# Self-loop edges counted per node in the setup, four gathers per tile in place of five, six gather buffers in place of three

**Profiler page.** How to read it: one execution, slowest core, us unless ns; L and a number is a source line. 1 busy time by engine, 2 the same in 40 slices (tenths; PEclk the granted TensorE clock), 3 DMA queues, 4 the chain that set the end, 5 groups by cost and what they waited for, 6 DMA issues and landing times.

```text
span 9383.3 us, 311202 instructions
## 1 busy us (share of the span) xinstructions
PE 7002.6 (75%) x128691; PEld 5978.8 (64%) x128692; DVE 7411.2 (79%) x16871; ACT 2629.0 (28%) x6519; POOL 5105.8 (54%) x4469
## 2 busy tenths in 40 slices
PE   3666666668888887887777777756578777748988
PEld 2333333348877887887777676655567766637887
DVE  7888888869988997887888766555567766668998
ACT  0000000013333332333555433311133322224443
POOL 0000000026667776776666588777778867755554
PEclk8887787879999999999999888877888888869999
DMA  3211111147777777777666777777777777748888
GB/s 87 66 46 46 46 47 51 46 130 205 203 209 205 208 207 205 206 203 209 179 176 179 201 211 211 216 217 203 222 214 205 206 225 212 209 117 228 225 225 193
DMA packets 1186021, 1618.18 MB, mean 172 GB/s; under 512 B 421509, under 2 KB 864808, under 8 KB 1181691
## 3 DMA queue, kind: packets, MB, share of 16 engines
q1 hardware_dynamic: 916698, 898.54, 35.7%
q10 hardware_dynamic: 126656, 482.46, 15.0%
q0 software_dynamic: 141280, 217.70, 11.4%
HBM read 1034.03 MB, written 564.09 MB: 170 GB/s over the span
## 4 chain that ended last, share of the span: by engine, by line
issue 32%; DVE 23%; PE 18%; POOL 14%; DMA 7%; DVEq 5%; ACT 1%; SPq 0%; ACTq 0%; POOLq 0%
POOL work L910 14%; DMA work<-node_rows,work 5%; DVE work L1916 4%; DVE work L1891 4%; PE ps_agg L1142 3%; DVE hs L1882 2%; PE ps_pair L1089 2%; PE ps_gate L1186 2%; DVE work L1872 2%; PE ps_agg L1120 1%; PE ps_agg L1122 1%; PE ps_agg L1121 1%; DVE work L1911 1%; DVEq L1898 1%; PE ps_gate L1188 1%
## 5 line engine op out<-in xcount | busy, mean ns | idle before, releaser
L910 POOL DMA_INDIRECT work<-node_rows,work x4410 | 5049.1, 1145 | 2197.8 <-issue 1408.1
L1142 PE MATMUL ps_agg<-work 128*128 128x64 bf16 (+1 forms) x29400 | 1152.6, 197 | 769.4 <-DMA work<-node_rows,work 693.7
L1120 PE MATMUL ps_agg<-work 120*128 120x64 bf16 (+1 forms) x12544 | 1433.2, 201 | 249.4 <-DVE work L1916 241.0
L1142 PEld LDWEIGHTS ps_agg<-work 128*128 128x128 bf16 x29400 | 1039.1, 101 | 825.0 <-issue 753.1
L1121 PE MATMUL ps_agg<-work 120*128 120x64 bf16 x12544 | 1426.9, 201 | 17.6 <-issue 17.3
L1122 PE MATMUL ps_agg<-work 120*128 120x64 bf16 x12544 | 1427.2, 201 | 11.1 <-issue 11.1
L1120 PEld LDWEIGHTS ps_agg<-work 120*128 120x128 bf16 x12544 | 1240.8, 104 | 287.2 <-issue 286.0
L1121 PEld LDWEIGHTS ps_agg<-work 120*128 120x128 bf16 x12544 | 1228.8, 104 | 27.0 <-issue 13.9
L1122 PEld LDWEIGHTS ps_agg<-work 120*128 120x128 bf16 x12544 | 1223.6, 103 | 9.7 <-issue 9.4
L1089 PE MATMUL ps_pair<-rows_now,work 128*128 128x64 bf16 x26112 | 1040.8, 200 | 133.7 <-DMA work<-src_onehots 55.3
L1911 DVE TENSOR_TENSOR work<-work 120x1024 f32<-120x1024 f32 x784 | 955.6, 1219 | 188.1 <-DMA work<-bounce_f 187.7
(11 more groups left out here) (323 smaller groups left out, 12115.4 us busy)
## 6 DMA issues: line engine op xcount, KB each, us to landing
bounce_f<-work ACTq DMA_DIRECT2D x816, 480.0 KB
work<-bounce_f SPq DMA_DIRECT2D x784, 480.0 KB
work<-src_onehots SPq DMA_DIRECT2D x918, 256.0 KB
bounce<-work ACTq DMA_DIRECT2D x102, 727.5 KB
work<-bounce SPq DMA_DIRECT2D x98, 727.5 KB
work<-node_rows,work POOLq DMA_INDIRECT x4410
work<-grid_vals SPq DMA_DIRECT2D x49, 960.0 KB, 5.0
node_rows<-stage SPq DMA_DIRECT2D x686, 48.0 KB
```

Source lines behind the costliest of these rows:

```text
L910: pool.indirect_dma_start(out=ring[:, at.slot3() * LB + b, 0:3 * H], out_offset=None, in_=table_of(at.p), in_offset=bass.IndirectOffsetOnA ...
L1120: mm(acc[:, to:to + n], hot, low[at.two()][0:ROWS, b, 0:n], start=b == 0, stop=False)
L1142: last = mm(acc[:, k * TYPE_W:k * TYPE_W + n], hot, ring[:, u * LB + b, x * H:x * H + n], start=False, stop=end and p < P_GIN1 and k == K ...
```

**Timings so far.**

| | before |
|---|---|
| median of 3 runs | 9373.61 us (9371.31 to 9383.71) |
| the profiled execution | 9385.09 us, span 9383.3 us |
| PE busy | 7002.6 us (75%) |
| VectorE (DVE) busy | 7411.2 us (79%) |
| ScalarE (ACT) busy | 2629.0 us (28%) |
| GpSimd (POOL) busy | 5105.8 us (54%), 5049.1 of it in 4410 gathers |
| gathers' DMA queue | 217.70 MB, 11.4% of the 16 DMA engines' span |

**Task.**

```python
def step(feat, _):                                   # gated graph layer, 4 steps
    transformed = jnp.einsum('nd,khd->knh', feat, W) + b[:, None, :]
    msgs = transformed[etypes, src]
    a = jax.ops.segment_sum(msgs, dst, num_segments=num_nodes)
    return (_gru_cell(a, feat, w_ih, w_hh, b_ih, b_hh), None)
...
def _gin_conv(x, src, dst, Wa, ba, Wb, bb):          # twice
    agg = jax.ops.segment_sum(x[src], dst, num_segments=x.shape[0])
    return jax.nn.relu((x + agg) @ Wa + ba) @ Wb + bb
...
def _gcn_conv(x, W, b, edge_index, n_nodes):
    loops = jnp.arange(n_nodes, dtype=edge_index.dtype)
    src, dst = jnp.concatenate([edge_index[0], loops]), jnp.concatenate([edge_index[1], loops])
    ...
    msg = (x @ W)[src] * norm[:, None]
    return jax.ops.segment_sum(msg, dst, num_segments=n_nodes) + b
...
msg = feat[src] * weight[:, None]                    # SAGE
neigh_sum = jax.ops.segment_sum(msg, dst, num_segments=n)
```

**Patch.** A self-loop no longer enters the grid or the list of leftovers. The setup marks an edge whose source is its destination; GpSimd, idle there before, makes a sixth small record per tile for it, with the number of self-loops of each type per node, and the sum of their weights and their number plus one. This record is placed by the same matmuls as the others. The leftovers are then held in four batches of 128, so each tile has four gathers. In each pass VectorE adds the node's own row times that number or weight when it takes the tile's sums; in the middle passes this takes in the node's own term too, and the three matmuls with the identity go. Gathers have six buffers of a tile. The core of the diff:

```diff
-LB = 5
+LB = 4
 LEFT = LB * P
+RECS = LB + 1
...
-    ring = c.take(3 * LB * CW, bf16).rearrange("p (s f) -> p s f", f=CW)
-    grec = [c.take(3 * GB, bf16).rearrange("p (a g) -> p a g", a=3) for _ in range(3)]
-    edge_ws = [c.take(6 * GB, bf16).rearrange("p (a g) -> p a g", a=3) for _ in range(2)]
+    ring = c.take(6 * LB * CW, bf16).rearrange("p (s f) -> p s f", f=CW)
...
-    lrec = [c.take(LB * 8, fp32).rearrange("p (g f) -> p g f", f=8) for _ in range(6)]
+    lrec = [c.take(RECS * 8, fp32).rearrange("p (g f) -> p g f", f=8) for _ in range(6)]
...
-    rows_gathered = [sem(f"rows_gathered{i}") for i in range(3)]
+    rows_gathered = [sem(f"rows_gathered{i}") for i in range(6)]
...
         def load_recs(at, more):
+            if not (isinstance(at.i, int) and at.base + more < 6):
+                sp.wait_ge(sum_taken, at.tiles(more - 5))
+                sp.sem_inc(sp_ran, 1)
             sp.dma_start(lrec[at.slot6(more)].rearrange("p n f -> p (n f)"), left_recs.ap()[ds(at.d(more) * P, P), :]
...
+        def own_fields(q, par):
+
+            two, to = win[par], left_now[:, :, :, LB, :]
+            pool.wait_ge(own_known, q + 1)
+            pool.sem_inc(pool_ran, 1)
+            g.tensor_scalar(own_here, own, 0.0, None, ALU.is_lt)
+            for k in range(K):
+                g.tensor_scalar(own_type[:, :, :, k], two[:, :, :, TYPE], float(k), None, ALU.is_equal)
+            pool.drain()
+            flags = own_here.rearrange("p t (n o) -> p t n o", o=1)
+            g.tensor_tensor(to[:, :, :, 0:K], own_type, flags.to_broadcast([P, 2, WC, K]), ALU.mult)
+            g.tensor_tensor(to[:, :, :, K:LV], two[:, :, :, W0:W2 + 1], flags.to_broadcast([P, 2, WC, LV - K]), ALU.mult
+                            ).then_inc(own_made, 1)
+
+        def own_sums(q):
+
+            to = left_out[:, :, LB, :]
+            pool.wait_ge(left_copied, q * 2 + 2)
+            pool.sem_inc(pool_ran, 1)
+            g.tensor_tensor(to[:, :, 0:LV], to[:, :, 0:LV],
+                            room_all[:, ds(q * 2, 2)].rearrange("p (t o) -> p t o", o=1).to_broadcast([P, 2, LV]), ALU.mult)
+            pool.drain()
+            g.tensor_tensor(own_two, to[:, :, 0:2], to[:, :, 2:4], ALU.add)
+            g.tensor_tensor(own_one[0], to[:, :, K], to[:, :, K + 1], ALU.add)
+            pool.drain()
+            g.tensor_tensor(own_one[1], own_two[:, :, 0], own_two[:, :, 1], ALU.add)
+            g.tensor_tensor(to[:, :, OWN_W], own_one[0], to[:, :, K + 2], ALU.add)
+            pool.drain()
+            g.tensor_scalar(to[:, :, OWN_N], own_one[1], 1.0, None, ALU.add).then_inc(own_mended, 1)
+
+        def own_pair(q, par):
+            for t in range(2):
+                pool.wait_ge(left_placed[t], q)
+            pool.sem_inc(pool_ran, 1)
+            own_fields(q, par)
+            own_sums(q - 1)
+
+        own_fields(0, 0)
+        with pool.Fori(0, (WPAIRS - 1) // 2) as h:
+            for par in range(2):
+                own_pair(h * 2 + (par + 1), (par + 1) % 2)
+        own_sums(WPAIRS - 1)
...
-            pool.wait_ge(tile_summed, at.tiles(CREDIT_T - 2))
-            pool.sem_inc(pool_ran, 1)
+            if not (isinstance(at.i, int) and at.base < 6):
+                pool.wait_ge(tile_summed, at.tiles(CREDIT_T - 5))
+                pool.sem_inc(pool_ran, 1)
             for b in range(LB):
                 pool.indirect_dma_start(
-                    out=ring[:, at.slot3() * LB + b, 0:3 * H], out_offset=None, in_=table_of(at.p),
+                    out=ring[:, at.slot6() * LB + b, 0:3 * H], out_offset=None, in_=table_of(at.p),
                     in_offset=bass.IndirectOffsetOnAxis(ap=lrec[at.slot6()][:, b, IDX:IDX + 1].bitcast(i32), axis=0)
-                ).then_inc(rows_gathered[at.slot3()], 16)
+                ).then_inc(rows_gathered[at.slot6()], 16)
...
+            pe.wait_ge(own_made, q + 1)
             if not first:
                 pe.wait_ge(left_copied, q * 2)
             for t in range(2):
                 for n in range(WC):
-                    last = mm(ps_pair[t][:, 0:LB * LV], lane_hot[t][:, n, :],
+                    last = mm(ps_pair[t][:, 0:RECS * LV], lane_hot[t][:, n, :],
                               left_now[:, t, n, :, :].rearrange("p b v -> p (b v)"), start=n == 0, stop=n == WC - 1)
                 last.then_inc(left_placed[t], 1)
...
-            p, u, acc = at.p, at.slot3(), ps_agg[at.half()]
+            p, u, acc = at.p, at.slot6(), ps_agg[at.half()]
             if b == 0:
                 pe.wait_ge(loh_made, at.tiles(1))
-                pe.wait_ge(rows_gathered[u], at.uses3(3) * (16 * LB))
+                pe.wait_ge(rows_gathered[u], at.uses6(6) * (16 * LB))
             end = b == LB - 1
             ohs = loh_at[at.half()]
             if p < P_SAGE:
@@ -1141,12 +1204,7 @@
                         n = H + (1 if p == 0 and x == 2 else 0)
                         last = mm(acc[:, k * TYPE_W:k * TYPE_W + n], hot,
                                   ring[:, u * LB + b, x * H:x * H + n], start=False,
-                                  stop=end and p < P_GIN1 and k == K - 1 and x == 2)
-                if end and p >= P_GIN1:
-                    for x in range(3):
-                        last = mm(acc[:, 0:H], eye_bf[:, :],
-                                  rows_now[:, ds(at.d(), 1), x * H:(x + 1) * H].rearrange("p o f -> p (o f)"),
-                                  start=False, stop=x == 2)
+                                  stop=end and k == (K if p < P_GIN1 else 1) - 1 and x == 2)
...
-                left_over_batch(at, 3)
                 if prev is not None and at.p == P_GCN:
                     second_product(prev)
-                left_over_batch(at, 4)
+                left_over_batch(at, 3)
...
+            v.tensor_tensor(own_f, src_l[:, at], dst_l[:, at], ALU.is_equal)
...
+            v.scalar_tensor_tensor(out=own_at, in0=dl_i, scalar=float(LEFT), in1=own_f, op0=ALU.add, op1=ALU.mult)
+            v.tensor_scalar(other, own_f, -1000.0, 1000.0, ALU.mult, ALU.add)
...
+            v.scalar_tensor_tensor(out=below96, in0=own_f, scalar=0.0, in1=below96, op0=ALU.is_equal, op1=ALU.mult)
...
+            v.tensor_tensor(word(PEN), other, own_at, ALU.subtract)
...
+            v.scalar_tensor_tensor(out=placed, in0=own, scalar=0.0, in1=left, op0=ALU.is_lt, op1=ALU.add)
...
-            elif at.p in (P_GIN2B, P_SAGE):
+            elif at.p < P_SAGE:
+                v.tensor_reduce(out=own_x[at.half()][:, :],
+                                in_=tile(rows_now, at).rearrange("p (a f) -> p f a", a=3), axis=AX.X, op=ALU.add)
+            if at.p in (P_GIN2B, P_SAGE):
...
         def take_sums(at, careful=False):
             p, acc = at.p, ps_agg[at.half()]
             more = extra[:, at.place(), :]
+            own_rec = lrec[at.slot6()][:, LB, :]
+            if P_GIN1 <= p < P_SAGE:
+                dve.drain()
             dve.wait_ge(tile_summed, at.tiles(CREDIT_T + 1))
             if p < P_GIN1:
                 typed = acc[:, 0:K * TYPE_W].rearrange("p (k w) -> p k w", k=K)
+                to = agg_sb[:, :].rearrange("p (k f) -> p k f", k=K)
                 if p == 0:
-                    v.tensor_copy(counts[:, ds(at.d(), 1), 1:K + 1].rearrange("p o k -> p (o k)"), typed[:, :, H])
-                v.tensor_copy(agg_sb[:, :].rearrange("p (k f) -> p k f", k=K), typed[:, :, 0:H])
+                    v.tensor_tensor(counts[:, ds(at.d(), 1), 1:K + 1].rearrange("p o k -> p (o k)"), typed[:, :, H],
+                                    own_rec[:, 0:K], ALU.add)
+                v.tensor_tensor(to, own_rec[:, 0:K].rearrange("p (k o) -> p k o", o=1).to_broadcast([P, K, H]),
+                                state[at.half()][:, 0:H].rearrange("p (o f) -> p o f", o=1).to_broadcast([P, K, H]),
+                                ALU.mult)
+                dve.drain()
+                v.tensor_tensor(to, to, typed[:, :, 0:H], ALU.add)
...
-                    last = v.tensor_reduce(out=to, in_=acc[:, 0:3 * H].rearrange("p (a f) -> p f a", a=3), axis=AX.X,
-                                           op=ALU.add)
+                    v.tensor_reduce(out=to, in_=acc[:, 0:3 * H].rearrange("p (a f) -> p f a", a=3), axis=AX.X,
+                                    op=ALU.add)
+                    dve.drain()
+                    v.scalar_tensor_tensor(out=to, in0=tile(xs, at), scalar=own_rec[:, OWN_W:OWN_W + 1], in1=to,
+                                           op0=ALU.mult, op1=ALU.add)
                 else:
-                    last = v.tensor_copy(to, acc[:, 0:H])
+                    last = v.scalar_tensor_tensor(out=to, in0=own_x[at.half()][:, :], scalar=own_rec[:, OWN_N:OWN_N + 1],
+                                                  in1=acc[:, 0:H], op0=ALU.mult, op1=ALU.add)
```

More of the change, by code:

```diff
@@ L57 @@
 LV = W2 + 1
+OWN_W, OWN_N = K, LV
 CW = 3 * H + 2
@@ L149, in build @@
     msgs = [c.take(K * RUN, bf16).rearrange("p (k b f) -> p k b f", k=K, f=CW) for _ in range(3)]
```

(53 more changed lines are left out.)

30 lines of the change are left out of this document (16 added, 14 removed).

**Effect.** Run time went down by 3.4%.

| | before | changed |
|---|---|---|
| median | 9378.66 us (9371.31 to 9389.55, 4 runs) | 9064.62 us (9048.76 to 9078.90, 4 runs) |
| ratio, 95% interval | | 0.9664 (0.9644 to 0.9684) |
| span of the profiled execution | 9383.3 us | 9076.7 us |

The account below looks back on a forecast made before the run. The prediction took POOL's gathers to bound the four middle passes. From 9374 us it took 470 off there, added 20 in the typed passes and took 10 off in the last: about 8910 us, between 8760 and 9100.

Parts of the forecast that it names:

- The pace of the gathers: Middle passes: POOL's gathers bind at 1.58 us each, 7.87 us per tile with five, 6.3 us with four.
- the DMA engines below the limit: Middle passes: DMA, busy 6.0 of 7.87 us per tile, loses about 0.2 us and does not bind.
- The size in the middle passes: Middle passes: 6.65 us per tile, so 1.2 us x 392 tiles = 470 us off.
- The deeper buffering: Gathers' buffers: more of them add little, as POOL waited only 3.1 us for buffers in 400 us.
- The typed passes: Typed (GRU) passes: one-hot and 12 matmuls saved against product and drain, balance +0.05 us x 392 tiles = +20 us.
- The last pass and the setup: Last pass, bound by VectorE, gains perhaps 10 us; setup moves small ops from VectorE to POOL and changes nothing.
- The strongest other side: Transfers pace the middle passes (only 40 us gained), typed passes pay the product's full 0.42 us (165 us): 9500 us.
- The sum: Whole kernel: 9374 - 470 + 20 - 10 = about 8910 us.

**Why the prediction was right in direction and in its middle passes' cause, and off in two sizes.**

**The main cause.** The kernel became 3.4% faster, 9378.66 to 9064.62 us, because GpSimd issues four gathers instead of five per tile in the four middle passes, where its gathers paced the tile before. These passes fell from 3107.2 to 2723.0 us. With four gathers and only three buffers the kernel took 9062.2 us. With a fifth gather added to that, whose rows nothing reads, and all other work as changed, it took 9494.9 us, and its middle passes 3113.9 us, the time of before.

**The pace of the gathers: right for the kernel before, and after the change in one pass of four.** The prediction read from the profile of before that in 400 us of the second middle pass POOL issued 254 gathers, 1.58 us each, hardly waiting for a buffer (3.1 us), while TensorE stood 124.6 us waiting for rows. After the change the same pass has 253 gathers in 400 us, 1.58 us again, and TensorE waits 79.2 us for them. That is how to tell a pacing engine: it waits for nobody, another waits for it, and its own interval does not move when its work per tile shrinks. All three are needed. In the first middle pass the interval is 1.58 us after the change too, but TensorE waits for no gathered row there, nor in the third and fourth.

**Where the limit went.** The prediction held the DMA engines below the limit, with 6.0 us of busy time per tile less 0.2 us. Before the change the gathers were 42 to 47% of the chain of waits that ended last, in stretches of the first, third and fourth middle pass. After it they are 52% of it in the second alone. In the first the store to `bounce_f` and the load back from it are 18.2% and 21.1% of the chain, at a DMA share of 0.91, and VectorE waits 37.2 us in 500 for the rows loaded back. In the fourth they are 12.6% and 19.9%. So in these two passes the round trip through memory came to the fore, which the DMA engines' busy time per tile did not show. This rests on the chain of waits; no run here changed the round trip.

**Where the interval comes from.** A gather's median is 957 ns, with 0.3 us between two. The longer ones are mostly those that overlap VectorE's large instructions. A stretch of the timeline before (start, duration, instruction; POOL, then VectorE), of the first middle pass:

```profile
5701.10 1.03 POOL L910 DMA_INDIRECT work<-node_rows,work  x1 [0.30 <-issue]
5702.43 1.66 POOL L910 DMA_INDIRECT work<-node_rows,work  x1 [0.30 <-issue]
5704.39 0.95 POOL L910 DMA_INDIRECT work<-node_rows,work  x1 [0.30 <-issue]
5705.64 1.41 POOL L910 DMA_INDIRECT work<-node_rows,work  x1 [0.30 <-issue]
```

```profile
5702.04 1.23 DVE L1916 TENSOR_TENSOR work<-work 120x1024 bf16<-120x1024 f32 x1
...
5705.02 1.22 DVE L1872 TENSOR_TENSOR work<-iota_bf,dl_all 120x2048 bf16<-120x2048 bf16 x1
5706.15 1.22 DVE L1911 TENSOR_TENSOR work<-work 120x1024 f32<-120x1024 f32 x1
```

The gather at 5702.43 runs beside L1916 and takes 1.66 us, that at 5705.64 beside L1872 and L1911 takes 1.41 us; the one at 5704.39, of which only the end overlaps L1872, takes 0.95 us. Over the whole trace before, the 285 gathers of 1.88 us or more overlap L1911, a subtraction of two fp32 operands in SBUF, for 898 ns on average, and the 3181 of at most 1.12 us for 57 ns. The 1341 gathers that overlap none of the three instructions take 0.98 us on average, the 1592 that overlap them for 0.7 us or more take 1.41 us (all worked out from the start and end times in the trace). The Trainium skill's page "SBUF — State Buffer", section "SBUF: two separate sides", says that VectorE and GpSimd share a pair of ports as an exclusive lock, and that VectorE takes it in a 2-port mode "or with two SBUF inputs (only against a GpSimd op that reads SBUF)". The three instructions above have two inputs in SBUF, and a gather reads its row numbers there. This trace agrees as far as those overlaps show it. No run here took the overlap away, and a longer gather also has more time to overlap something.

**The size in the middle passes: 384 us, not 470.** The prediction took 6.65 us per tile for all four passes, on the ground that VectorE was busy only 4.4 us per tile. That number came from the second middle pass alone. The first two passes gave 218 us, 1.11 us per tile, near the 1.2 us put down. The last two gave 166 us, 0.85 us per tile. By pass, the 6.65 us came out at 6.76, 6.50, 7.23 and 7.30 us (time of the pass over 98 tiles). In the third, which ends in a layer norm, VectorE was busy 588.66/98 = 6.0 us per tile before and 618.67/98 = 6.3 us after, because it now also sums the node's own row and scales it. There the limit moved: TensorE waited 0 us for gathered rows and 68.9 us in 500 for VectorE's parts, VectorE was busy 456 of 500 us, and the clock was at 1.00, the 2.4 GHz level throughout. The step that was mis-sized is the one measurement, of the second pass, taken for four passes of different work.

**The deeper buffering: right.** It was said to add little, and with three buffers the time was 9062.2 us against 9064.6 us. POOL's wait for TensorE turned into a wait for the records of the leftovers, 1132.0 us over the run, as their loads stay four tiles ahead. Neither costs time here: where the gathers pace, more room brings nothing, and where they do not, three buffers were enough.

**The typed passes: +76 us, not +20.** The prediction balanced a one-hot of 372 ns and twelve matmuls saved against a product and a drain, and named the full price of the product, 165 us, only as the other side. That price was the true one: with the product left out the typed passes took 3209.9 us, 167 us less than changed. Against the 3300.4 us of before this shows both terms: all that was saved came to 90 us, and the product costs 167 us. The step that failed is the place of the product. It stands after the wait for the tile's last matmul and ahead of TensorE's transposes, so TensorE's wait there grew from 163 to 368 us over the four typed passes (added up from the trace), in a stretch of the fourth from 1.19 to 1.66 us per tile. The saved one-hot stood elsewhere in VectorE's order. With the product computed one tile earlier, the same work otherwise and three buffers in both, the typed passes took 3259.7 us instead of 3373.2 us, and the kernel 8975.8 us instead of 9062.2 us. That is the better form of this change.

**The last pass and the setup.** They were put at -10 and 0 us and came at +11 and -10 us. The last pass also has its new multiply-add and a drain ahead of the transposes, and TensorE's wait there grew from 85.7 to 104.2 us.

**The strongest other side** had two halves. That the product would cost its full 165 us came true (167 us). That transfers would pace the middle passes and leave 40 us of gain did not: the gain was 384 us before the round trip through memory and VectorE set the next limit.

**The sum.** -384 + 76 + 11 - 10 = -307 us in the profiled executions, where -470 + 20 - 10 had been forecast. The range of 8760 to 9100 us held 9064.6 us, near its upper end, since both misses went the same way: 86 us in the middle passes and 56 us in the typed ones.

**What to carry to other kernels.**

Price the engine that paces by its interval per piece of work, busy time and gap together, and check it in each pass of different work, since the next engine's limit differs from pass to pass. Work taken from one engine and given to another must be placed: here the same product costs about 163 us between the last matmul and the transposes, and about 50 us one tile earlier. Before paying for more buffers, look in the profile whether the filling engine waits for room in the stretch where another waits for its data; here it waited 3.1 us in 400, and doubling the buffers brought nothing.

**What the runs showed of the hardware.**

The granted clock in a stretch of the fourth typed pass was 0.96 before the change and 0.87 with it, and 0.89 with the product left out, although TensorE's wait ahead of the transposes was then that of before (1.20 and 1.19 us per tile). With twelve matmuls of zeros per tile added in this pass it was 0.89, and the pass took no longer (957 us, against 968 us). At the lower clock one fp32 product of TensorE took 607 ns instead of 495 ns. These products stand between VectorE's sums and the gates that it waits for, and VectorE's wait for the gates grew from 12.7 to 37.1 us in 600. The Trainium skill's page "TensorE: Matmul & The Clock Gate", section "Part 1: The HAM clock gate", says that "the default state is throttled, and activity releases the throttle"; the middle passes agree (0.82 before, 0.89 with four gathers, 0.80 again with the fifth), as TensorE stood waiting for gathered rows where the clock was low. In the fourth typed pass the runs here do not show what decided it.
